# Silu as one ScalarE function in place of tanh and a VectorE product, decays grouped, three decay buffers

## The diff under test

Silu is evaluated by one ScalarE instruction, for the blocks and for the gate; the VectorE products and the buffers `th` and `thg` are gone, and the constants are no longer halved. For the blocks ScalarE writes the final output; for the gate it reads the bank and so is what frees it. `z` has four buffers for three and `dec` three for two. On ScalarE the two decays of a step stand near each other, late in the step, and the head of the scores behind them; VectorE's product of the first half (`weigh`) and GpSimd's second mask move with them.

```diff
+NZ, ND = 4, 3
-        z = sb("z", [P, 3, L])
-        th = sb("th", [P, 2, L])
-        thg = sb("thg", [P, 2, CH])
+        z = sb("z", [P, NZ, L])
-        dec = sb("dec", [P, 2, HH * P])
+        dec = sb("dec", [P, ND, HH * P])
+        def wait_bank(eng, pos):
+            if pos < NPB:
+                return
+            was = PROJ[pos - NPB]
+            if was[0] == "A":
+                eng.wait_ge(blk_free, was[1] + 1)
+            else:
+                eng.wait_ge(sg_done, 2 * was[1] + was[2] + 1)
+        def dec_buf(T, h):
+            return dec[:, (2 * T + h) % ND, :]
...
-            def tanh(n):
+            def silu(n):
...
-                wait_pos(act, xc_done, n - 1)
-                act.wait_ge(blk_free, PPOS[("A", n)] + 1)
-                A(th[:, n % 2, 0:w], z[:, n % 3, 0:w], ACT.Tanh).then_inc(th_done, 1)
+                act.wait_ge(blk_free, n + 1)
...
+                dst = {JB: BT[:, g % 2, :], JC: CT[:, g % 2, :]}.get(j, z[:, n % NZ, :])
+                A(dst, z[:, n % NZ, lo:w], ACT.Silu).then_inc(xc_done, 1)
...
-                A(thg[:, h, :], proj[pos % NPB][:, :], ACT.Tanh, scale=0.5 / WS).then_inc(thg_done, 1)
+                wait_pos(act, gm_done, 2 * T + h - 1)
+                act.wait_ge(blk_done, pos + 1)
+                A(sg[:, h, :], proj[pos % NPB][:, :], ACT.Silu, scale=1.0 / WS).then_inc(sg_done, 1)
...
 ScalarE, step(T):
                 tap0(s)
                 x_evac(s - LAG)
-                tanh(s - 1)
+                silu(s - 1)
                 squares(T - 1, 1)
...
-                tanh(s)
-                gate_tanh(T, 0)
+                silu(s)
+                gate_silu(T, 0)
                 scores_evac(T + 1)
                 s_head(T, 1)
                 norm(T - 1)
                 heads_of(1)
                 tap0(s + 1)
                 x_evac(s + 1 - LAG)
-                decay(T + 1, 0)
                 gT_head(T - 1, 0)
-                tanh(s + 1)
                 heads_of(2)
+                silu(s + 1)
...
-                tanh(s + 2)
+                silu(s + 2)
                 squares(T, 0)
-                gate_tanh(T, 1)
+                gate_silu(T, 1)
+                decay(T + 1, 0)
                 heads_of(4)
                 tap0(s + 3)
                 x_evac(s + 3 - LAG)
-                s_head(T + 1, 0)
+                decay(T + 1, 1)
                 heads_of(5)
-                tanh(s + 3)
-                decay(T + 1, 1)
-                heads_of(6)
                 tap0(s + 4)
                 x_evac(s + 4 - LAG)
+                silu(s + 3)
+                s_head(T + 1, 0)
+                heads_of(6)
...
 VectorE:
-            def conv_out(n):
-                V.scalar_tensor_tensor(dst, th[:, n % 2, lo:w], 1.0, z[:, n % 3, lo:w], op0=ALU.add, op1=ALU.mult).then_inc(xc_done, 1)
-            def gate(T, h):
-                V.scalar_tensor_tensor(sg[:, h, :], thg[:, h, :], 1.0, proj[gate_pos(T, h) % NPB][:, :], op0=ALU.add, op1=ALU.mult).then_inc(blk_free, 1)
...
                 tap(s + 2, 2)
-                weigh(T + 1, 0)
                 tap(s + 2, 3)
...
                 tap(s + 3, 3)
                 rest_of(4)
+                weigh(T + 1, 0)
...
 GpSimd, step(T):
                 gated(T, 0)
+                mask(T + 1, 1)
                 x_dt(T + 1, 0)
                 y_sum(T, 1)
                 scale_state(T, 1)
                 x_rest(T + 1, 0)
-                mask(T + 1, 1)
                 s_rest(T + 1, 0)
                 gated(T, 1)
```

More of the change, by code:

```diff
@@ L202, in build @@
         ones = dec[:, 0, 0:PRE]
-        wdt_raw = th[:, 0, :]
+        wdt_raw = sg[:, 0, :]
         def mod_row(m):
@@ L226, in build @@
         f_ga, f_gb = z[:, 0, :], z[:, 1, :]
-        f_x = [th[:, i, :] for i in range(MT)]
+        f_x = [z[:, 2 + i, :] for i in range(MT)]
         f_x1 = [xall[:, i, 0:D] for i in range(MT)]
@@ L243, in build @@
         lo_done = [sem(f"lo_done{i}") for i in range(NR)]
-        dec_ld = [sem(f"dec_ld{i}") for i in range(2)]
+        dec_ld = [sem(f"dec_ld{i}") for i in range(ND)]
         const_ready, silu_step, modps_done, mod_ready, pre_ready, rows_done, modcol_done = (
@@ L253, in build @@
         conv_ready, nw_ready = sem("conv_ready"), sem("nw_ready")
-        hi_done, blk_done, blk_free, tap0_done, tap_done, th_done, xc_done = (
-            sem(n) for n in ("hi_done", "blk_done", "blk_free", "tap0_done", "tap_done", "th_done", "xc_done"))
+        hi_done, blk_done, blk_free, tap0_done, tap_done, xc_done = (
+            sem(n) for n in ("hi_done", "blk_done", "blk_free", "tap0_done", "tap_done", "xc_done"))
         tx_done, tx_free, tg_done, tg_free = (sem(n) for n in ("tx_done", "tx_free", "tg_done", "tg_free"))
@@ L261, in build @@
         xdt_done, xw_done, xhi_done, xlo_done, xd_done = (sem(n) for n in ("xdt_done", "xw_done", "xhi_done", "xlo_done", "xd_done"))
-        intra_done, ysum_done, yall_done, thg_done, sg_done, gm_done, sq_done = (
-            sem(n) for n in ("intra_done", "ysum_done", "yall_done", "thg_done", "sg_done", "gm_done", "sq_done"))
+        intra_done, ysum_done, yall_done, sg_done, gm_done, sq_done = (
+            sem(n) for n in ("intra_done", "ysum_done", "yall_done", "sg_done", "gm_done", "sq_done"))
         rs_step, rstd_done, gn_done, ghi_done, out_done, acc_done = (
@@ L358, in scores_rest @@
             eng.wait_ge(shi_done, 2 * T + h + 1)
-            e.tensor_tensor(s_lo[:, h, :], dec[:, h, :], s_hi[:, h, :], ALU.subtract).then_inc(slo_done, 1)
+            e.tensor_tensor(s_lo[:, h, :], dec_buf(T, h), s_hi[:, h, :], ALU.subtract).then_inc(slo_done, 1)
         def gate_product(eng, e, T, h):
             eng.wait_ge(yall_done, 2 * T + h + 1)
-            eng.wait_ge(blk_free, gate_pos(T, h) + 1)
+            eng.wait_ge(sg_done, 2 * T + h + 1)
             gh = g_sb[:, T % 2, h * CH:(h + 1) * CH]
@@ L377, in load_dec @@
             def load_dec(T, h):
-                wait_pos(sp, slo_done, 2 * (T - 1) + h + 1)
+                u = 2 * T + h
+                wait_pos(sp, slo_done, u - ND + 1)
                 src = cum_dram.rearrange("m (g f h) i -> m g f (h i)", g=NG, f=2)[T % MT, T // MT, h, :]
-                sp.dma_start(dec[:, h, :], src.partition_broadcast(P)).then_inc(dec_ld[h], 16)
+                sp.dma_start(dec_buf(T, h), src.partition_broadcast(P)).then_inc(dec_ld[u % ND], 16)
             def load_wmod(m):
@@ L479, in project @@
                 pos = PPOS[("A", n)]
-                wait_pos(pe, blk_free, pos - NPB + 1)
+                wait_bank(pe, pos)
                 wait_split(pe, ("x", g, j // 2))
@@ L493, in x_transposes @@
                 wait_pos(pe, tx_free, x_block(n))
-                src = BT[:, g % 2, :] if j == JB else z[:, n % 3, :]
+                src = BT[:, g % 2, :] if j == JB else z[:, n % NZ, :]
                 order = (2, 3, 0, 1) if j != JB and g % 2 == 0 else (0, 1, 2, 3)
@@ L577, in gate @@
                 pos = gate_pos(T, h)
-                pe.wait_ge(blk_free, pos - NPB + 1)
+                wait_bank(pe, pos)
                 if m == 0:
@@ L747, in tap0 @@
                 pos, w = PPOS[("A", n)], width(j)
-                if n >= 3:
-                    if BLOCKS[n - 3][1] in (JB, JC):
-                        act.wait_ge(xc_done, n - 2)
+                if n >= NZ:
+                    if BLOCKS[n - NZ][1] in (JB, JC):
+                        act.wait_ge(xc_done, n - NZ + 1)
                     else:
-                        act.wait_ge(tx_done, x_block(n - 3) + 1)
+                        act.wait_ge(tx_done, x_block(n - NZ) + 1)
                 act.wait_ge(blk_done, pos + 1)
-                A(z[:, n % 3, 0:w], proj[pos % NPB][:, 0:w], ACT.Identity, bias=conv_b(g, j), scale=conv_w(g, j, 3)).then_inc(tap0_done, 1)
-            def tanh(n):
+                A(z[:, n % NZ, 0:w], proj[pos % NPB][:, 0:w], ACT.Identity, bias=conv_b(g, j), scale=conv_w(g, j, 3)).then_inc(tap0_done, 1)
+            def silu(n):
                 if block(n) is None:
                     return
-                w = width(BLOCKS[n][1])
-                wait_pos(act, xc_done, n - 1)
-                act.wait_ge(blk_free, PPOS[("A", n)] + 1)
-                A(th[:, n % 2, 0:w], z[:, n % 3, 0:w], ACT.Tanh).then_inc(th_done, 1)
+                g, j = BLOCKS[n]
+                lo, w = (CPAD if j == JC else 0), width(j)
+                act.wait_ge(blk_free, n + 1)
+                if j == JB and g >= 2:
+                    act.wait_ge(tx_done, TXPOS[("s", MT * (g - 2) + MT - 1)] + 1)
+                if j == JC and g >= 2:
+                    act.wait_ge(is_done, ISPOS[("int", MT * (g - 2) + MT - 1, 1)] + 1)
+                dst = {JB: BT[:, g % 2, :], JC: CT[:, g % 2, :]}.get(j, z[:, n % NZ, :])
+                A(dst, z[:, n % NZ, lo:w], ACT.Silu).then_inc(xc_done, 1)
             def x_evac(n):
@@ L803, in gT_head, with gate_silu @@
```

(49 more changed lines are left out.)

## The computation

```python
xBC = silu(conv_general_dilated(xin, conv_w, ...) + conv_b)     # 4 taps, depthwise
hs, Bm, Cm = split(xBC)                                         # 128 heads x 64, 8 groups x 128 (B and C)
Ldec = where(mask, exp(cum_i - cum_j), 0)
scores = einsum('bcihn,bcjhn->bcijh', Cc, Bc) * Ldec * dt
y = einsum('bcijh,bcjhp->bcihp', scores, xc) + y_inter + D * x
g = y * silu(gate)
gg = g.reshape(b, l, G, GS)
g = gg * rsqrt(mean(gg * gg, -1) + EPS) * norm_w
attn = g @ out_w.T
```

## Baseline

| | before |
|---|---|
| time, median of 3 (range) | 740.64 us (737.87 to 741.04) |
| span of the profiled execution, slowest core | 740.7 us |
| spans of the eight cores | 726.7 to 740.7 us |
| busy share PE / DVE / ACT / POOL | 84% / 84% / 62% / 61% |
| mean granted TensorE clock, per core | 0.899 to 0.947 |

### Profiler output for the unedited kernel

How to read it: one execution, slowest core, us unless ns; L and a number is a source line. 1 busy time by engine, 2 the same in 40 slices (tenths; PEclk the granted TensorE clock), 3 DMA queues, 4 the chain that set the end, 5 groups by cost and what they waited for, 6 DMA issues and landing times.

```text
span 740.7 us, 9881 instructions; the slowest of 8 cores (726.7 to 740.7 us)
## 1 busy us (share of the span) xinstructions
PE 618.7 (84%) x3268; PEld 305.0 (41%) x3268; DVE 622.8 (84%) x780; ACT 460.6 (62%) x892; POOL 451.9 (61%) x338
## 2 busy tenths in 40 slices
PE   3567988878999999998798889879887989559686
PEld 0233433434454545454344444434443445234332
DVE  3268977999899997999899989998999899947736
ACT  1463575756775767686676767766776677624521
POOL 0000139757794959585977698769876987675200
PEclk9967999999888888889999999999999999888789
DMA  8582334432434233521343144324342424008100
GB/s 213 12 286 81 101 143 142 130 128 86 142 115 142 86 99 119 182 79 38 134 137 120 65 142 133 124 86 143 114 142 86 142 86 142 30 29 239 61 0 30
DMA packets 46821, 83.49 MB, mean 113 GB/s; under 512 B 23857, under 2 KB 24369, under 8 KB 46642
## 3 DMA queue, kind: packets, MB, share of 16 engines
q1 hardware_dynamic: 46498, 82.72, 35.8%
q10 hardware_dynamic: 272, 0.13, 0.1%
HBM read 82.18 MB, written 0.66 MB: 112 GB/s over the span
## 4 chain that ended last, share of the span: by engine, by line
DVE 28%; PE 22%; POOL 21%; issue 14%; ACT 6%; DMA 5%; SPq 4%; ACTq 0%; POOLq 0%; DVEq 0%
DVE z L1005 8%; PE bank L470 5%; PE bank L471 5%; PE bank L472 5%; DVE wo_lo L352 4%; POOL xall L1407 3%; DVE z L1023 3%; DVE wg_lo L352 3%; DMA raw<-in_w 3%; POOL g_sb L1419 3%; POOL s_lo L359 2%; DVE wx_lo L352 2%; POOL xdt_lo L1399 2%; POOL dec L1433 2%; POOL g_sb L366 2%
## 5 line engine op out<-in xcount | busy, mean ns | idle before, releaser
L1005 DVE SCALAR_TENSOR_TENSOR z<-bank,conv_c,z 128x511 f32<-128x511 f32 (+3 forms) x240 | 171.0, 716 | 13.3 <-ACT z L755 9.8
L470 PE MATMUL bank<-hT_hi,wx_hi 128*128 128x512 f16 (+1 forms) x320 | 127.4, 398 | 23.8 <-DVE z L1005 16.3
L471 PE MATMUL bank<-hT_lo,wx_hi 128*128 128x512 f16 (+1 forms) x320 | 127.2, 397 | 0.0
L472 PE MATMUL bank<-hT_hi,wx_lo 128*128 128x512 f16 (+1 forms) x320 | 127.0, 397 | 0.0
L359 POOL TENSOR_TENSOR s_lo<-dec,s_hi 128x1024 f16<-128x1024 f32 x28 | 67.1, 2396 | 65.2 <-ACT s_hi L844 65.2
L764 ACT ACTIVATE th<-z 128x512 f32<-128x512 f32 x80 | 48.3, 604 | 92.5 <-DVE z L1005 92.3
L834 ACT ACTIVATE dec<-dec,cols 128x128 f32<-128x128 f32 x256 | 78.0, 389 | 19.4 <-POOL dec L1433 19.4
L755 ACT ACTIVATE z<-bank,conv_c 128x512 f32<-128x512 f32 x80 | 59.7, 746 | 41.7 <-PE bank L472 41.7
L352 DVE SCALAR_TENSOR_TENSOR wo_lo<-raw,nw,wo_hi 128x512 f16<-128x512 f32 x64 | 82.8, 1332 | 2.3 <-ACT wo_hi L739 2.1
L1433 POOL TENSOR_SCALAR_AFFINE_SELECT dec<-dec 128x1024 f32<-128x1024 f32 x32 | 46.6, 1459 | 61.3 <-DMA dec<-cum_dram 61.3
L352 DVE SCALAR_TENSOR_TENSOR wx_lo<-raw,wx_hi 128x1024 f16<-128x1024 f32 x40 | 61.0, 1524 | 8.9 <-ACT wx_hi L739 8.9
(11 more groups left out here) (189 smaller groups left out, 1445.8 us busy)
## 6 DMA issues: line engine op xcount, KB each, us to landing
raw<-in_w SPq DMA_DIRECT2D x104, 512.0 KB, 7.9
dec<-cum_dram SPq DMA_DIRECT2D x32, 512.0 KB, 5.6
wo_hi<-in_wmod SPq DMA_DIRECT2D x6, 512.0 KB, 10.1
wo_lo<-in_wmod SPq DMA_DIRECT2D x6, 512.0 KB, 11.7
xall<-in_x SPq DMA_DIRECT2D x1, 1024.0 KB, 8.4
wg_hi<-in_wb SPq DMA_DIRECT2D x1, 1024.0 KB, 10.2
z<-gate_dram SPq DMA_DIRECT2D x2, 256.0 KB, 11.3
th<-in_x SPq DMA_DIRECT2D x2, 256.0 KB, 12.3
```

The costliest lines, as they stand in the source:

```text
L470: mm(out_ap, ah, bh, start=(k == 0), stop=False)
L471: mm(out_ap, ah, bl, start=False, stop=False)
L472: last = mm(out_ap, al, bh, start=False, stop=(k == n_k - 1))
L1005: V.scalar_tensor_tensor(z[:, n % 3, s:w], proj[pos % NPB][:, 0:w - s], conv_w(g, j, 3 - s), z[:, n % 3, s:w], op0=ALU.mult, op1=ALU.add). ...
```

## Forecast, written ahead of the run

VectorE and TensorE were taken to share the bound, TensorE's 33.0 us a step becoming the floor. Steps give 29 us, the prologue perhaps 3, the crowded step end takes some 3 back: 740.6 - 29 gives 712 us, range 690 to 738.

## Measured

Change in run time: +6.0%.

The changed kernel takes 786.12 us (785.06 to 787.13), the kernel before 740.84 us (737.87 to 743.94) beside it: a ratio of 1.060 with a 95% interval of 1.056 to 1.064, 45 us slower. The profiled execution took 786.99 us, its span is 785.2 us.

A forecast was written before the change was run, and what follows sets the result against it.

The forecast's parts named there:

- relieving VectorE brings about 29 us: In the steps, VectorE loses 5.7 us a step of products; sixteen steps at 1.8 us net give 29 us.
- the 35.4 forecast: Step length: VectorE at about 32 us and TensorE keeping 2 to 3 us of gaps give about 35.4 us.
- the forecast had 3 us: Prologue: its 12 products, about 10 us of VectorE, give perhaps 3 us.
- the 92 us removed: VectorE work removed, 70.2 us block and 21.5 us gate products; TensorE's floor allows at most 67 us gain.
- two loads a step of 1.28 us: ScalarE, each step: Silu and Exp taken not to share a table, so two loads, 41 us in all.
- ScalarE's added 41 us: Table loads over the steps, taking ScalarE to 29.2 us a step plus what surrounds a load.
- the late decays: First decay, 3.1 us, stands with a load ahead of block s+3's heads and taps, about 7 us.
- the crowded end of the step: End of the step, where squares wait for the late scores on GpSimd: takes some 3 us back.
- VectorE waiting 2 to 3 us for the taps of block s+3: VectorE has some 4 us of work in about 7 us, so waits 2 to 3 us each step.
- A slower kernel, with a chance of 0.14: Whole kernel: slower by over 0.5%, chance 0.14; faster by over 0.5% had 0.79.

The follow-up runs named there:

- old order, no loads: The changed kernel with ScalarE, VectorE and GpSimd back in the order of the kernel before, and Tanh in both places of Silu: 705.04 us, ratio 0.953 to the kernel before.
- new order, no loads: The changed kernel with Tanh in both places of Silu, order, buffers and operation counts kept: 742.10 us, ratio 1.003 to the kernel before.

## Afterwards

### Why the prediction was wrong

The main cause of the 45 us: on ScalarE, which works in fixed order, the regrouping put `s_hi`, the fp16 head of the first half's scores, behind both decays, the eviction of the step's last block and two table loads, and GpSimd's `s_lo`, the subtraction that leaves their rest, waits for it. GpSimd's wait there rose from 65.2 to 188.6 us. With the regrouping alone undone, Silu and its table loads kept, the kernel took 726.0 us, against 786.1 us with it and 740.8 us before the change.

In every second step the wait closes a loop: GpSimd's late `s_lo` holds TensorE's score product, TensorE's transposes then end late, and ScalarE's eviction ahead of `s_hi` waits for them (1.2 us in the step read). In the other steps ScalarE runs from the second gate to `s_hi` without a wait, 12.5 us.

Taking the regrouping and the loads away, one at a time and together, parts the outcome in three, each a difference of ratios times 740 us: the relief of VectorE, with the additional buffers of `z` and `dec`, gives 35 us (old order, no loads: 705.0 us), the regrouping takes 37 (new order, no loads: 742.1 us), the loads take 42 (both: 786.1 us). The parts depend on the order in which they are taken: in the old order the loads take 21.5 us, and on top of them the regrouping takes 58.

The prediction, step by step:

- Two engines near their limit, VectorE at 35.0 and TensorE at 33.0 us of a 37.2 us step, so relieving VectorE brings about 29 us: right in kind, with its two parts mis-sized. Without loads and without regrouping the relief brought 35 us. In the profiled executions the steps, from ScalarE's first gate function to its last, shrank by 19 us (576.4 to 557.0, 35.9 us a step against the 35.4 forecast, where the forecast had set more waits against it), and the first gate came 15 us earlier (123.4 to 108.6 us), of which 3 us had passed before the first block's tap, so 12 us, for which the forecast had 3 us. The sum also gave the gain of a step with five blocks to all 16 steps; the 68 blocks behind the prologue fill 13.6 of them. VectorE was 88 us less busy in that kernel, near the 92 us removed, and 107 us less in the changed kernel, where other VectorE operations were shorter too.
- Exp and Tanh alternate without a table load, Silu and Exp use different tables, two loads a step of 1.28 us: right. The trace before has 3 loads in all, the last at 48.9 us, and none between the first gate at 123.4 us and the last at 699.8 us, where tanh and exponentials alternate. The trace after has 30 between the first gate and the last, two for each of the 15 steps that prepare decays, and 38 in all. What surrounds a load, left open in the sum, was next to nothing: a gate's silu ends at 472.24, the load runs from 472.26 to 473.54 and the first exponential starts at 473.56 us.
- The step that failed: ScalarE's added 41 us and the late decays were set against its free time (29.2 us busy of a 37.2 us step) and priced at next to nothing, with "some 3" us over the whole kernel for the crowded end of the step, where the late scores hold up GpSimd and the squares. That crowded end was the bound. Rows of the kernel before would have shown it: there 2.56 us lay on ScalarE between the second gate's start and `s_hi` (417.56 and 420.12 us below), and in the new order a load, two decays of 2.4 us, another weight piece, tap, eviction, a second load and a silu come between, some 10 us, in front of an engine that already waited 3.5 to 6.7 us for it in each of the steps read.

```profile
417.56 0.58 ACT L810 ACTIVATE thg<-bank 128x512 f32<-128x512 f32 x1
...
420.12 1.06 ACT L844 ACTIVATE s_hi<-dec 128x1024 f16<-128x1024 f32 x1
```

- VectorE waiting 2 to 3 us for the taps of block s+3, the fourth of the step: it was there and larger, 4.54 and 4.88 us in the two steps read.
- A slower kernel, with a chance of 0.14, is what came: ScalarE's fixed order held `s_hi` up. It stood 12.5 and 14.1 us behind the gate in place of 2.6. Of the 9.9 and 11.5 us more, the two loads are 2.6 us and the rest is what else stood newly ahead of it, with a wait of 1.2 us for TensorE's transposes in the second.

Which part of the regrouping costs: with the second decay, its mask, the silu of block s+3 and `s_hi` left late (no loads) the kernel took 752.6 us, 47 us over the old order; putting the first decay late as well did not add to it. So the first decay's place alone is not the cause where there are no loads. With `s_hi` moved up ahead of block s+4 but left behind both decays the kernel still took 771.3 us, so its place behind that block is not all of it either. How the 47 us divide among the pieces moved was not run.

TensorE's clock is a rival for a part. The mean granted clock of the cores was 0.903 to 0.915 in the changed kernel's four executions, 0.919 to 0.947 in those of the kernel before beside the experiments, and 0.935 to 0.955 in the new order without loads. Single cores that were granted 0.910 to 0.930 took, in the median, 736.9 us before, 773.5 us after, 747.5 us in the new order without loads and 707.9 us in the old order without loads (only four and two cores for the last two). So at a like clock 37 of the 45 us remain, and the three parts read 29, 40 and 26 us in place of 35, 37 and 42. In the changed kernel's trace the clock fell from 0.94 (440 to 520 us) to 0.82 (520 to 600 us), and a step that ends with the wait for TensorE's transposes took 46.6 us there against 42.3. No run held the clock, so it is not shown whether the lower clock comes from TensorE's longer waits.

The four loads a step of the old order cost half as much in all (21.5 us for 65) as the two of the new order (42 us for 35). Bringing the two decays near each other lowered the count of loads from 68 to 38 and not the time: the kernel with 68 loads took 726.0 us, those with 38 took 750.8, 771.3 and 786.1 us. The first of these three had both decays together at the early place of the first one.

### What to carry to other kernels

Free time of an engine that works in a fixed program order is not slack: ScalarE was busy 62% of the span before, and the regrouping still cost 37 us with no load in the steps. Before work is put on it, follow the instruction that another engine waits for and count what will newly stand ahead of it in program order. Weigh a saved table load (1.28 us) against what the grouping holds up; here a load cost a quarter of its length in the old order and most of it in the new one, where `s_hi` stands behind it. Where a change has a gain and a reorder that serves it, try the gain in the old order first: here Silu in the old order, with the additional buffers, took 726.0 us, 2% faster than before, and it is the regrouping made for its sake that lost.

### What the runs showed of the hardware

- A table load took 1283 ns in the mean of every group of loads in every trace. In the changed kernel's trace 36 of the 38 began within 0.02 us of the end of the instruction ahead, and behind 36 the next one began within 0.02 us; the others had 0.12 to 0.71 us.
- Silu and Exp do not share a table: there were 30 loads between the first gate and the last with the two decays of a step near each other, 60 with the decays apart, and none in either order with Tanh in place of Silu.
- Some operations of VectorE and GpSimd that were not changed became shorter when the VectorE products were gone. In the old order without loads VectorE's `wo_lo` went from 1332 to 1203 ns in the mean and GpSimd's `s_lo` from 2396 to 2158 ns, while VectorE's `wx_lo` went from 1524 to 1645; in the changed kernel they took 1155, 2153 and 1496 ns. GpSimd's busy time fell from 451.9 to 436.0 and 417.8 us. No run tested why.
- Tanh, Exp, Copy, Identity and Square run in the steps without any load: 3 loads in the whole kernel before, the last at 48.9 us, and 3 with Tanh in place of Silu.
